# Mamba block with RWKV feed-forward: the scan runs over the state divided by delta, its exponents are summed on TensorE, and B for the scans lies in PSUM

## The diff under test

The scan's state becomes k_t = h_t / delta_t. Then k_t = exp(A·delta_t + ln delta_(t-1) − ln delta_t) · k_(t-1) + B_t, so the second input is B itself and no product delta·B is made; the sum over the states is multiplied by delta once per tile, on VectorE, in PSUM (`times_delta`). The partitions of a scan are now 8 channels × 16 states, so that one B tile [128, 512] serves all 16 scans of a tile and all tiles of a chunk: a small matmul replicates it (`x_rows`), ScalarE copies it to SBUF (for GpSimd) and to PSUM (for the scans). The exponents come from TensorE: a matmul with 64 rows in bf16 for each group of 8 channels (high and low parts of delta, of ln delta and of ln delta one step earlier, against high and low parts of A and ±1), two groups into a two-bank tile p_e, and ScalarE takes the exponential of both groups, 1024 elements, at once into SBUF (`decay`). ScalarE also makes ln delta and the bf16 high parts, GpSimd the low parts (`split`); they go to DRAM and back to be laid out by rows (`rows_out`, `rows_in`), with the weights of the exponents, 256 KB a tile. The sum over the states takes another 0/1 matrix for each group. The dense matmuls have four banks in place of three, and the order on TensorE and ScalarE is new. Chosen parts of the diff:

```diff
-ND = 3
+ND = 4
+TINY = 2.0 ** -60
+PACE = 50
-    s_B = [sb(f"s_B{p}", [128, 2, TC], F32) for p in range(NP)]
-    s_bd = [sb(f"s_bd{i}", [128, 2, TC], F32) for i in range(2)]
-    s_bp = [sb(f"s_bp{i}", [128, 2, TC], F32) for i in range(3)]
+    s_brep = [sb(f"s_brep{i}", [128, TC], F32) for i in range(2)]
+    s_f = sb("s_f", [128, 4, TC], F32)
+    s_sp = [sb(f"s_sp{i}", [128, 4, TC + 2], BF16) for i in range(2)]
+    s_x = sb("s_x", [128, 2, NP, TC], BF16)
+    s_dec = sb("s_dec", [128, 3, 2, TC], F32)
-    s_hb = [sb(f"s_hb{i}", [128, 2, TC], F32R) for i in range(2)]
+    s_hb = [sb(f"s_hb{i}", [128, 2, TC], F32R) for i in range(3)]
-    p_a = [psum(f"p_a{i}") for i in range(3)]
-    p_dl = psum("p_dl")
+    p_e = psum("p_e", 2)
+    p_B = psum("p_B")
...
 # SyncE
+        def rows_out(g):
+            sp = s_sp[g % 2]
+            w.wait_ge(g_split, g + 1)
+            if g >= 2:
+                w.wait_ge(d_x, 32 * (g - 1))
+            rows = dl_rows[g % 2].rearrange("r s t -> s r t")
+            sync.dma_start(out=rows[:, 0:4], in_=sp[:, :, 1:TC + 1]).then_inc(d_rows, 16)
+            sync.dma_start(out=rows[:, 4:8:2], in_=sp[:, 0:4:2, 1:TC + 1]).then_inc(d_rows, 16)
+            w.wait_ge(d_carry_in[g % 2], 16 * (g // 2 + 1))
+            sync.dma_start(out=rows[:, 5:8:2], in_=sp[:, 1:4:2, 0:TC]).then_inc(d_rows, 16)
...
+        def rows_in(g):
+            w.wait_ge(d_rows, 48 * (g + 1))
...
+            for b in range(2):
+                sync.dma_start(out=s_x[64 * b:64 * b + 64, g % 2], in_=rows_of(g)[:, 8 * b:8 * b + 8, :]
+                               ).then_inc(d_x, 16)
+            sync.dma_start(out=s_wx[g % 2][:], in_=wx_bf[:, g % KE * 1024:(g % KE + 1) * 1024]
+                           ).then_inc(d_wx[g % 2], 16)
...
 # TensorE
+        def exponents(P):
+            g, p = P // NP, P % NP
+            w.wait_ge(d_x, 32 * (g + 1))
+            w.wait_ge(d_wx[g % 2], (g // 2 + 1) * 16)
+            if P:
+                w.wait_ge(a_exp, P)
+            for b in range(2):
+                rows = slice(64 * b, 64 * b + 64)
+                i = mm(p_e[:, b * TC:(b + 1) * TC], s_wx[g % 2][rows, p * 128:(p + 1) * 128],
+                       s_x[rows, g % 2, p, :], True, True)
+            i.then_inc(pe_e, 1)
+
+        def state_sum(g, p):
+            if p == 0 and g:
+                w.wait_ge(v_gate, g)
+            w.wait_ge(g_hb, g * NP + p + 1)
+            hb = s_hb[(g * NP + p) % 3]
+            mm(p_Y[:], pair_sel(g, p, 0), hb[:, 0, :], p == 0, False)
+            mm(p_Y[:], pair_sel(g, p, 1), hb[:, 1, :], False, p == NP - 1).then_inc(pe_sum, 1)
...
 # ScalarE
-            act.activation(p_a[(g * N + n) % 3][:], s_dl[g % 2][:], AF.Exp,
-                           scale=s_A[:, i:i + 1]).then_inc(a_exp, 1)
+        def decay(P):
+            w.wait_ge(pe_e, P + 1)
+            if P >= 3:
+                w.wait_ge(v_scan, 2 * P - 4)
...
+            act.activation(flat(dec_of(P)), p_e[:], AF.Exp).then_inc(a_exp, 1)
-        def delta_psum(g):
+        def delta_log_of(g):
...
+            act.activation(s_f[:, 3], s_f[:, g % 3], AF.Ln, bias=s_tiny[:]).then_inc(a_ldl, 1)
+        def delta_high(g):
...
+            act.activation(s_sp[g % 2][:, 0:2, 1:TC + 1], delta_log(g % 3), AF.Copy
+                           ).then_inc(a_cast, 1)
...
 # VectorE
-                    out=h_of(g, p)[:, j, :], data0=p_a[(g * N + n) % 3][:],
-                    data1=b_of(g, p, j), initial=s_state[:, i:i + 1],
+                    out=h_of(g, p)[:, j, :], data0=dec_of(P)[:, j, :],
+                    data1=s_brep[g // KE % 2][:] if first else p_B[:],
+                    initial=s_state[:, i:i + 1],
                     op0=OP.mult, op1=OP.add).then_inc(v_scan, 1)
+        def times_delta(g):
+            w.wait_ge(pe_sum, (g + 1) * NP)
+            dve.scalar_tensor_tensor(out=p_Y[:], in0=s_f[:, g % 3], scalar=TINY, in1=p_Y[:],
+                                     op0=OP.add, op1=OP.mult).then_inc(v_dm, 1)
             if on:
                 scans(g, 1)
+            if 1 <= g <= TILES:
+                times_delta(g - 1)
             if on:
-                times_b(g, 2)
+                scans(g, 2, (0,))
             if 1 <= g <= TILES:
                 gate(g - 1)
...
 # GpSimd
+        def split(g):
...
+            pool.tensor_tensor(out=sp[:, 2:4, 1:TC + 1], in0=delta_log(g % 3),
+                               in1=sp[:, 0:2, 1:TC + 1], op=OP.subtract).then_inc(g_split, 1)
         def times_h(g, p):
...
+            pool.tensor_tensor(out=s_hb[P % 3][:], in0=h_of(g, p)[:],
+                               in1=s_brep[g // KE % 2][:].unsqueeze(1).to_broadcast([128, 2, TC]),
                                op=OP.mult).then_inc(g_hb, 1)
...
             if live(c):
-                times_b(g, 6)
-                times_h(g, 3)
-                times_b(g, 7)
-                times_h(g, 4)
-                times_h(g, 5)
+                for p in range(6):
+                    times_h(g, p)
+            if 0 <= g + 2 < TILES:
+                split(g + 2)
```

More of the change, by code:

```diff
@@ L35, in live @@
     return 0 <= c < NCH
[L38 to L60, removed]
 def jobs_of(c, m):
     jobs = []
[L66 to L74, removed]
+    ahead = live(c + 1) and 4 <= m <= 11
@@ L75, in jobs_of @@
+    behind = live(c - 1)
+    e = 2 * m - 8
     if live(c + 1) and m == 12:
         jobs += [("xp", c + 1)]
[L77 to L84, removed]
+    if live(c + 1) and m == 13:
+        jobs += [("xb", c + 1)]
@@ new lines, in jobs_of @@
+    if ahead:
+        jobs += [("u", c + 1, e), ("u", c + 1, e + 1)]
+    if behind and 1 <= m <= 3:
+        jobs += [("out", c - 1, m - 1, 0), ("out", c - 1, m - 1, 1)]
+    if behind and m == 4:
+        jobs += [("out", c - 1, 3, 0)]
+    if behind and m in (6, 7):
+        jobs += [("x1t", c - 1, k) for k in range(4 * m - 24, 4 * m - 20)]
+    if behind and 8 <= m <= 11:
+        jobs += [("k", c - 1, 2 * m - 16)]
+    if behind and m >= 12:
+        jobs += [("r", c - 1, m - 12, 0)]
+    if ahead:
+        jobs += [("conv", c + 1, e), ("conv", c + 1, e + 1)]
@@ L597, in slot @@
                 sync.dma_start(out=prep_dst(m), in_=prep_buf(m)).then_inc(d_prep_out[m % 2], 16)
+        for i in range(4):
+            keep_wx(i)
         for c, m in SLOTS:
@@ L666, in x_proj, with x_rows, x_b, x_t @@
                 yield 1
+        def x_rows(c, i):
+            bk, done = claim("xt" if i else "xb", c)
+            w.wait_ge(*readout("xp", c))
+            mm(bk[:], s_selx[:, i * 128:(i + 1) * 128], s_xdbl, True, True).then_inc(done, 1)
+            yield 4
+        def x_b(c):
+            yield from x_rows(c, 0)
+        def x_t(c):
+            yield from x_rows(c, 1)
         def out_proj(c, q, h):
             bk, done = claim("out", c, q, h)
-            if c < LAST:
-                w.wait_ge(d_wb, wb_v(c, q))
+            if c < LAST and q % 2:
+                w.wait_ge(d_wko, (2 * c + q // 2 + 1) * 16)
+            elif c < LAST:
+                w.wait_ge(d_wb, wb_v(c, q // 2))
             elif q < 3:
@@ L815, in tensor_program, with next_e @@
             g = c * KE + m
+            run, spent = dense(c, m), 18 if c == LAST and m in (6, 7) else 0
+            total = max(PACE, sum(UNITS[key[0]] for key in jobs_of(c, m)))
+            if 1 <= m <= 4 and 0 <= c - 1 < LAST:
+                total += 8
+            rc, rq = (c - 1, m - 13) if m >= 13 else (c - 2, 3) if m == 0 else (-1, 0)
+            def next_e(k):
+                if 0 <= g * NP + 2 + k < TILES * NP:
+                    exponents(g * NP + 2 + k)
+            next_e(0)
@@ new lines, in tensor_program @@
+            upto(0.3)
+            if 1 <= g <= TILES:
+                skip(g - 1)
+            upto(0.33)
+            next_e(3)
+            upto(0.38)
+            if live(c):
+                state_sum(g, 0)
+            upto(0.45)
+            next_e(4)
+            if live(c):
+                state_sum(g, 1)
+            upto(0.55)
+            if live(c):
+                state_sum(g, 2)
+            upto(0.58)
+            next_e(5)
+            upto(0.66)
+            if live(c):
+                state_sum(g, 3)
@@ L826, in tensor_program @@
-            if live(c):
-                skip(g)
-            run, spent = dense(c, m), 0
-            total = sum(UNITS[key[0]] for key in jobs_of(c, m))
-            if 1 <= m <= 4 and 0 <= c - 1 < LAST:
-                total += 8
-            if live(c):
-                for p, share in enumerate((0.08, 0.3, 0.48, 0.62, 0.8, 0.9)):
-                    upto(share)
-                    state_sum(g, p)
     def scalar_program(act):
@@ L876, in u_copy @@
                 w.wait_ge(*full("conv", c - 1, e + 14))
[L877 removed]
+                w.wait_ge(*full("xt", c - 1))
             if c:
@@ L1038, in slot, with exp, silus @@
-            exp(7)
+            kept = 0 <= c - 1 < LAST
+            ahead = live(c + 1) and 4 <= m <= 11
```

(110 more changed lines are left out.)

527 lines of the change are left out of this document (261 added, 266 removed).

## The program it belongs to

```python
# attention part: x (4096, 1024) of one core, inner width 2048, 16 states
u, z = split(x @ in_proj_w.T)                  # each (T, 2048)
u = silu(causal depthwise conv of 4 taps over u)
x_dbl = u @ x_proj_w.T                         # (T, 17): dt_in and B
dt_in, Bmat = x_dbl[..., :1], x_dbl[..., 1:]   # B: 16 values per token
delta = softplus(dt_in * dt_w[:, 0] + dt_b)    # (T, 2048)
A = -exp(A_param)                              # (2048, 16)
# for every token t:
h = exp(A * d_t[..., None]) * h + d_t[..., None] * b_t[:, None, :]
y = einsum('bdn,bn->bd', h, b_t)
y = (ys + u * D_param) * silu(z)
x = layernorm(x + y @ out_w.T + out_b)
# feed-forward part, with x_prev the row before
r = sigmoid((mu_r * x + (1 - mu_r) * x_prev) @ W_r.T)
k = square(relu((mu_k * x + (1 - mu_k) * x_prev) @ W_k.T))
x = layernorm(x + r * (k @ W_v.T))
```

## Baseline

| | |
|---|---|
| median of 3 runs | 3605.35 us (3603.86 to 3613.96) |
| profiled execution, slowest core | span 3594.2 us (cores: 3581.0 to 3594.2) |
| TensorE matmul busy | 2520.2 us, 70%, x11503 |
| TensorE weight load busy | 1360.9 us, 38% |
| VectorE busy | 3375.3 us, 94% |
| ScalarE busy | 2550.7 us, 71% |
| GpSimd busy | 3374.0 us, 94% |
| chain that ended last | VectorE 29%, issue 26%, GpSimd 17%, ScalarE 13%, TensorE 10%, DMA 3% |
| DMA | 316.05 MB, 381541 packets, mean 88 GB/s |

### Profiler output for the unedited kernel

How to read it: one execution, slowest core, us unless ns; L and a number is a source line. 1 busy time by engine, 2 the same in 40 slices (tenths; PEclk the granted TensorE clock), 3 DMA queues, 4 the chain that set the end, 5 groups by cost and what they waited for, 6 DMA issues and landing times.

```text
span 3594.2 us, 52506 instructions; the slowest of 8 cores (3581.0 to 3594.2 us)
## 1 busy us (share of the span) xinstructions
PE 2520.2 (70%) x11503; PEld 1360.9 (38%) x11648; DVE 3375.3 (94%) x3366; ACT 2550.7 (71%) x4132; POOL 3374.0 (94%) x1536
## 2 busy tenths in 40 slices
PE   5456647777676876678767786767867777666786
PEld 2122214334442354334433344433534335332455
DVE  2999999999999999999999999999999999999975
ACT  3778775777767777677777777677776777666754
POOL 1999999999999999999999999999999999999980
PEclk9567657899888997889978898889988799777898
DMA  6654433222432224222341324413242232311132
GB/s 113 160 120 101 105 99 85 51 72 85 140 72 55 72 85 131 64 69 73 104 118 49 83 69 112 113 37 96 67 145 67 51 92 79 127 60 46 61 109 80
DMA packets 381541, 316.05 MB, mean 88 GB/s; under 512 B 274968, under 2 KB 301476, under 8 KB 372976
## 3 DMA queue, kind: packets, MB, share of 16 engines
q1 hardware_dynamic: 366896, 285.29, 28.0%
q0 software_dynamic: 14336, 27.40, 5.4%
HBM read 306.79 MB, written 42.75 MB: 97 GB/s over the span
## 4 chain that ended last, share of the span: by engine, by line
DVE 29%; issue 26%; POOL 17%; ACT 13%; PE 10%; DMA 3%; DVEq 1%; SPq 1%; ACTq 0%; POOLq 0%
DVE s_hall L1176 22%; POOL s_hb L1379 12%; PE p_d L608 7%; ACT p_a L848 6%; DVE s_bd L1156 5%; POOL s_bp L1370 4%; PE p_Y L608 3%; ACT L848 2%; DMA s_state<-s_hall 2%; ACT s_dl L858 1%; DVEq L109 1%; DVE s_stat L1218 1%; POOL s_bp L1367 1%; ACT s_kk L1001 0%; ACT s_x1T L957 0%
## 5 line engine op out<-in xcount | busy, mean ns | idle before, releaser
L1379 POOL TENSOR_TENSOR s_hb<-s_hall,s_B 128x1024 fp32r<-128x1024 f32 x1024 | 2403.0, 2381 | 95.3 <-DVE s_hall L1176 67.3
L848 ACT ACTIVATE p_a<-s_dl,s_A 128x512 f32<-128x512 f32 x2048 | 1400.5, 688 | 649.4 <-DVE s_hall L1176 646.4
L1176 DVE TENSOR_TENSOR_SCAN s_hall<-p_a,s_state,s_bd 128x512 f32<-128x512 f32 x1224 | 1482.7, 1260 | 11.6 <-ACT p_a L848 5.8
L608 PE MATMUL p_Y<-s_hb,s_identr 128*128 128x512 f32 x2048 | 894.0, 523 | 738.2 <-POOL s_hb L1379 737.4
L1176 DVE TENSOR_TENSOR_SCAN s_hall<-p_a,s_state,s_bp 128x512 f32<-128x512 f32 x824 | 994.0, 1259 | 16.0 <-ACT p_a L848 11.7
L1370 POOL TENSOR_TENSOR s_bp<-s_dl,s_B 128x1024 f32<-128x1024 f32 x384 | 914.9, 2383 | 0.1
L608 PEld LDWEIGHTS p_Y<-s_hb,s_identr 128*128 128x128 f32 x2048 | 388.1, 226 | 1081.3 <-issue 1053.4
L1156 DVE TENSOR_TENSOR s_bd<-p_dl,s_B 128x1024 f32<-128x1024 f32 x584 | 692.2, 1203 | 49.0 <-ACT p_dl L869 48.8
L608 PE MATMUL p_d<-s_xbf,s_wz 128*128 128x512 bf16 x960 | 329.6, 449 | 18.2 <-DMA s_wz<-win_bf 8.8
L608 PE MATMUL p_d<-s_wb,s_u 128*128 128x256 bf16 x1856 | 276.2, 302 | 0.0
L608 PE MATMUL p_d<-s_xbf,s_win 128*128 128x512 bf16 x851 | 243.8, 426 | 42.9 <-ACT s_sz L898 19.9
(11 more groups left out here) (115 smaller groups left out, 2318.4 us busy)
## 6 DMA issues: line engine op xcount, KB each, us to landing
s_wz<-win_bf SPq DMA_DIRECT2D x128, 256.0 KB, 2.9
s_B<-xd_row SPq DMA_DIRECT2D x64, 512.0 KB, 5.6
s_wb<-wout_bf SPq DMA_DIRECT2D x29, 1024.0 KB, 5.7
s_win<-win_bf SPq DMA_DIRECT2D x112, 256.0 KB, 5.0
s_wk<-wk_bf SPq DMA_DIRECT2D x56, 512.0 KB, 4.4
s_wb<-wr_bf SPq DMA_DIRECT2D x28, 1024.0 KB, 5.1
s_wk<-wv_bf SPq DMA_DIRECT2D x30, 512.0 KB, 5.8
s_state<-s_hall SPq DMA_DIRECT2D x896, 1.0 KB, 1.9
```

The lines of the kernel that those rows point to most:

```text
L608: return pe.matmul(out, lhsT, rhs, start=first, stop=last, skip_group_check=True)
L848: act.activation(p_a[(g * N + n) % 3][:], s_dl[g % 2][:], AF.Exp, scale=s_A[:, i:i + 1]).then_inc(a_exp, 1)
L1176: dve.tensor_tensor_scan(out=h_of(g, p)[:, j, :], data0=p_a[(g * N + n) % 3][:], data1=b_of(g, p, j), initial=s_state[:, i:i + 1], op0=OP. ...
L1379: pool.tensor_tensor(out=s_hb[q % 2][:], in0=h_of(g, p)[:], in1=s_B[p][:], op=OP.mult).then_inc(g_hb, 1)
```

## Forecast, written ahead of the run

The prediction took four engines at 19 to 23 us a tile, with tight buffers, as the bound: 23.6 us a tile gives 3020 us, plus 220 us head and tail and about 10 us extra, 3250 us, between 3070 and 3470 us.

## Timing with the edit

New time over old: 1.1507, so slower.

The changed kernel takes 4153.56 us (median of 6 runs, 4140.93 to 4189.76) against 3609.65 us for the kernel before on the same chips (6 runs): a ratio of 1.1507, 95% interval 1.1471 to 1.1543. It is 15% slower; 10% faster was forecast.

What follows compares the result with a forecast made beforehand.

Steps and rivals of the forecast that it cites:

- VectorE and GpSimd are full before: Per tile, busy engines where the change acts: VectorE drops from 25.8 to 21.1 us, GpSimd to 21.4 us.
- ScalarE stays about even: ScalarE per tile: 8 double-length exponentials replace 16, plus a logarithm and a cast; 19 to 20 us against 19.4.
- TensorE comes to at most 23.2 us a tile: TensorE per tile: 16 added matmuls cost 3.7 us on top of 19.5 us, 23.2 us at most.
- Four engines at 19 to 23 us make a tile of 23.6 us: Whole tile: four engines with tight buffers between them take 23.6 us, so 3020 us without head and tail.
- Head and tail grow by about 10 us: Outside the tiles: 220 us of head and tail, plus about 10 us for making weights and first DRAM trip.
- The way to slower: Shared two-bank tile: exponents and exponentials alternate, ScalarE needs 27.1 us a tile, kernel 3700 us; unlikely, slower overall 0.10.

## Looking back

### Why the prediction was wrong

The prediction was 3250 us, between 3070 and 3470 us, with 0.87 for faster. The kernel took 4153.56 us, 15.1% more than before. The differences below are from 4149.03 us, as in the experiments; from there to the kernel before it is 539 us.

**The main cause.** Weights come too late to TensorE, because SyncE issues them in its one in-order queue behind the stores of a tile's last states, behind other loads whose buffers are not free yet, and behind its waits for the exponents' rows. TensorE stands still for them (534 us of waits for DMA in the changed kernel, 35 us before), the last sums of the old tile stand behind it, and VectorE waits for these sums in front of the multiply by delta, 966.5 us in all. With nothing but SyncE's queue reordered, the same bytes and the same work, the kernel took 3795.22 us: 354 of the 539 us came back. In the slots 8 to 10 of chunks 1 to 6 a tile fell from 30.9 to 24.0 us. The place of the sums on TensorE counts less by itself: with the last sums of a tile put ahead of the next slot's dense matmuls on TensorE, and SyncE's queue as it was, VectorE's wait for the sums fell to 134.0 us, but the kernel took 4066.75 us, 82 us less, and VectorE waited for the exponentials (458.5 us) and the saved states (334.0 us) instead.

**The second cause.** The multiply by delta stands after only four scans of a tile, about 5 us after the last scan of the tile whose sums it needs. Put two scans later, it gave 155 us with the queue as changed (3994.21 us) and 157 us with the queue reordered, so this cause adds to the first. With both edits the kernel took 3638.35 us, beside 3594.7 us for the kernel before.

**The third, smaller.** The exponents' rows and their weights raise the traffic from 316 to 588 MB. With the rows cut to a sixteenth (340 MB), the changed kernel took 3993.93 us, 155 us less; with the queue reordered as well, 3690.03 us, 105 us less than with the order alone.

The granted clock of TensorE is not the cause: in an execution of the changed kernel at 4140.93 us the cores' mean clock was 0.83 to 0.84, and in the profiled one of the kernel before, with a span of 3594.2 us, 0.84 to 0.85.

Step by step:

- *VectorE and GpSimd are full before, and the change cuts their work to 21.1 and 21.4 us a tile.* Right, but for a slip in a reading (GpSimd is busy 436.18 us in the window, not 436.0). Their busy time fell from 3375.3 to 2812.7 and from 3374.0 to 2693.1 us; a scan stayed at 1259 ns, the added multiply takes 696 ns, the split 2074 ns.
- *ScalarE stays about even, at 19 to 20 us a tile.* A little too high: an exponential of 1024 elements takes 1023 ns, less than twice 688 ns, and ScalarE's busy time fell from 2550.7 to 2407.6 us.
- *TensorE comes to at most 23.2 us a tile.* As an upper bound, right: with the queue reordered it is busy 65.34 us in three tiles of the slots 8 to 10, 21.8 us each. With its exponents' matmuls cut from 512 to 64 columns and the rest left out, the changed kernel took 4155.81 us, no less, and with the queue reordered 3737.29 us, 58 us less than with the order alone; TensorE's work was not the bound.
- *Four engines at 19 to 23 us make a tile of 23.6 us.* This is the step that failed. It adds up work and takes for granted that each engine finds its inputs. The whole gain, 128 x 2.8 us, hangs on that. In place of 23.6 us a tile took 31.0 us in chunks 1 to 6. The step left SyncE out, although the diff puts six large transfers a tile and a wait for a round trip through DRAM into its queue, ahead of nearly everything else in the slot. And it did not ask what VectorE waits for at its new stop: before, GpSimd and VectorE were the slow engines, busy 98 to 99% of a window in the middle, and TensorE waited 35 us for loads in all. Once those two got faster, the time from the last scan to the landed load (7.5 us in one tile of slot 10) and from there to the multiply by delta (7.5 us) was laid open. TensorE stood still for a load 97 times, VectorE at the multiply 126 times in 128 tiles. The estimate itself is nearly met where the loads come in time: 24.0 us a tile in slots 8 to 10 with the queue reordered, and with the multiply two scans later besides, 23.6 us in the last chunk.
- *Head and tail grow by about 10 us.* Too low: the first tile's sums are ready 20 us later, and the end behind the last multiply is 12 us longer. More than that, the first chunk, in which the kernel also prepares its weights, runs at 35.3 us a tile in place of 27.0, 125 us that were not in the sum.
- *The way to slower: exponents and exponentials alternate on one tile, and ScalarE takes 27 us a tile, 3700 us.* It did not happen: the time is above 3700 us, and not for this reason. The wait is there (1024.7 us of ScalarE for the exponents) but it follows from TensorE's lateness and is not a bound of its own: with the same alternation, tiles of 24.0 us and below are seen. The right rival would have been the queue of loads.

A sum behind a matmul that waits for its weights waits too: in one tile of slot 10 the last two sums of the old tile stand in the chain of waits 4.2 and 6.8 us behind the start of the matmuls that had waited 4.78 us for their weights. The Trainium skill says that matmuls start and complete in program order (PSUM — Partial Sum Buffer, Engine vs sequencer instructions), and the trace agrees. The Trainium skill also advises (DMA: Bandwidth & Descriptors, Rules for kernel authors) to issue a DMA early and to wait on its semaphore late; reordering SyncE did the first, and was worth 354 us here.

What stays open: the 44 us by which the kernel with the queue reordered and the multiply later is still slower than the kernel before, and how far further loads at the end of a slot explain them. The slots 12 to 14, whose feed-forward weights still load at the slot's end into a single buffer, stay at 31.1 us there (27.0 in the kernel before). In such a slot the chain of waits of the reordered kernel reads

```profile
3201.84 0.59 SPq L480
...
3202.58 5.67 DMA s_wb<-wr_bf
...
3208.39 3.90 PE p_d L652 x15
```

with the load again behind the save of the last pair. A second buffer for these weights was not tried. Nor is it shown how the three causes split the 539 us exactly, since the rows and the order overlap (105 of 155 us are left), nor which of the loads that were moved gave how much of the 354 us, since they were moved together.

### What to carry to other kernels

Before adding up what a change takes off the full engines, list what the faster engines will ask for sooner, and follow each load back to its place in the queue that issues it: what stands ahead of it, and is any of that a product of the same tile. Put loads whose buffers are free ahead of stores and waits that depend on the running tile (354 us here). Sums that release an engine ahead of matmuls that need fresh weights helped little by themselves (82 us), as the wait came back elsewhere. A new stop in the middle of the slowest engine's order (here one multiply a tile) needs slack for the path from the last producer to it: 2.4 us more of it gave 155 us.

### What the runs showed of the hardware

- A scan with one input in PSUM takes 1259 ns; the 16 scans of the changed kernel with both inputs in SBUF took 2055 ns in the mean. Two inputs in SBUF alone do not slow them: the first two ran while GpSimd was idle and took 2.46 us together, and the other seven pairs, each beside a product of GpSimd, took 3.58 to 6.43 us. In the view by form of the changed kernel, and its timeline of VectorE:

```profile
L1337 DVE TENSOR_TENSOR_SCAN s_hall<-s_dec,s_state,s_brep 128x512 f32<-128x512 f32 x16 | 32.3, 2055 | 37.1 <-ACT s_dec L961 37.1
...
104.65 2.46 DVE L1337 TENSOR_TENSOR_SCAN s_hall<-s_dec,s_state,s_brep 128x512 f32<-128x512 f32 x2 [37.11 <-ACT s_dec L961]
...
658.97 6.43 DVE L1337 TENSOR_TENSOR_SCAN s_hall<-s_dec,s_state,s_brep 128x512 f32<-128x512 f32 x2
```

- The cores' mean granted clock of TensorE was 0.79 to 0.81 in one execution of the changed kernel (4171.88 us) and 0.83 to 0.84 in another (4140.93 us). With the exponents' matmuls cut it was 0.76 to 0.79 in the one execution (4155.81 us); that the cut lowers it is not shown. Over the three tiles of slots 8 to 10 it was 0.89 with TensorE busy 70.88 of 92.5 us in the changed kernel, and 1.00 (2.4 GHz) with 65.34 of 72.0 us with SyncE's queue reordered.
- The save of a pair of states moves 1 KB and lands in a median of 2.1 us in the changed kernel and 2.9 us with SyncE's queue reordered. Issued behind four loads of 384 KB in slot 1, one took 10.23 us in the reordered kernel, and a scan waited for it; VectorE's waits for these saves come to 130.9 us there.
